# A four-layer graph network on one core: gathered against counted tiles, steps of 50 order places, and gates by chunk

## The chip, the core and the metric

The kernel runs on one core of one Trainium2 chip. The metric is the device time of one execution in microseconds, the median of three runs. The core's engines are TensorE (PE; its weight loads are listed apart as PEld), VectorE (DVE), ScalarE (ACT), GpSimd (POOL) and SyncE (SP). DMAs are issued by SP, ACT and POOL.

## The reference

A graph of 12,500 nodes with 48 features and 400,000 edges, sorted by `dst`, goes through four layers, each followed by a layer norm of x plus the layer's result. Cut to what each layer sums over the edges:

```python
# first layer: a two-stage MLP on every edge, summed at dst
msg = relu(concat(x[dst], x[src], edge_attr) @ W1 + b1) @ W2 + b2
out = segment_sum(msg, dst)
# second layer: sums at dst, scaled by the degrees
agg = segment_sum((x * rsqrt(max(out_deg, 1))[:, None])[src], dst) * rsqrt(max(in_deg, 1))[:, None]
out = relu(where(in_deg > 0, agg, x) @ W.T + b)
# third layer: sums at src, by both ends' degrees
agg = segment_sum(norm[:, None] * x[dst], src);  out = relu(agg @ W.T + b)
# fourth layer: gated messages, summed at src
gate = silu(edge_attr_40 @ W1.T + b1) @ W2.T + b2 + sum(emb[z[src]] * (emb[z[dst]] @ adaptW.T))
msg = gate * x[dst] * (cos_cutoff(distance) * mult[dst])[:, None]
out = layernorm(x + segment_sum(msg, src) / segment_sum(mult[dst], src))
```

## The kernel before

The 400,000 edges are 3,125 tiles of 128 edges (one edge per partition). A group is `GT` = 25 tiles in `NCH` = 5 chunks of `CT` = 5, so there are 125 groups. Nodes are kept as `NB` = 98 blocks of 128. Eight stages follow one another behind barriers: a prologue, then `pass0` to `pass3`, each with an epilogue of its own; the passes are called the first to the fourth layer here. The engines run programs of their own in each stage, in the order written, and meet at semaphores.

**Second layer (`pass1`).** A group's 25 tiles are treated in two ways. The first `ST` = `SC` x 5 = 15 tiles are gathered: POOL fetches the rows of y of the 128 sources by an indirect DMA for each tile (L1086), and PE multiplies them with a one-hot of the destination (L1360). POOL has two buffers (`slot`) and may load group g when PE has finished group g - 2; SP loads the ids for it in between (L1044). The other `DT` = 10 tiles are dense: for each, DVE writes two one-hots (`one_hots`, L1201 and L1202), PE multiplies them to a matrix of counts, source by destination (`build`, L1315), ACT copies it to `adj` (L1071, two buffers in PSUM), and one product of all 98 node blocks with `adj` gives the sums of all dense tiles (`multiply`, L1334). A dense tile covers `WD` = 6 destination nodes a time; a group with a tile that spans more is run through a second body (`bodies`). In the same body the place of each edge in an order by source is found, by counting matmuls (L1320), with DVE between them (`blocks`, L1206, and `counts`, L1211), then a reduction (L1244). `add_sums` (L1160) adds the sums of the body before into `acc`, one instruction for each gathered chunk and each dense tile (3 + 10); only then may the product overwrite its PSUM. In the first `GROUPS[0]` groups DVE also numbers the blocks of the order (L1179, L1181).

**Third and fourth layer (`scatter_pass`, called for layer 2 and 3 as the reference counts).** For each group PE looks the rows of `dst` up by a one-hot from a window of nodes (L1941); ACT (`begin`, L2031 to L2033) and DVE (`take`, L1845 in the third, L1842 in the fourth layer) make the messages chunk by chunk, and POOL scatters them to `order` in memory, 25 indirect DMAs a group (L1758). ACT may refill a chunk when the scatters of the group before from that chunk have landed (`sc[c]`).

The order is cut into `PARTS` = 6 parts of `GROUPS` = 40, 28, 20, 15, 12 and 10 groups. While one part is scattered, the part before it is read back, one step of `RT` = sum(`RB`) = 40 tiles in each group: SP loads four blocks of ten tiles into `ordb` (L1685, each when the block's matmuls of the step before are done), DVE makes one-hots of their places (`block_digits`, L1790), PE sums ten tiles by matmul into one of two PSUM buffers (`block_reduce`, L1905 and L1907), and DVE adds them into `agg` (`block_sums`, L1804). So block b + 2 waits for the sum of block b. In an ordinary reading group DVE's order is: the window one-hots (L1826), the last sum of the step before, then `take` and `block_digits` in turns for each chunk, then the other sums. The first group of a part (`head`) waits for all scatters of the part before, and then runs digits and sums one by one. After the last scatter the remaining steps (9 of the 94 steps of a layer) run alone. The first 40 groups of either layer read nothing; there PE and ACT make the fourth layer's gates from `edge_attr` as jobs of one group each (`jobs`, `some_jobs`), two in each of 39 groups of the third layer (`GATES2`), two in 8 and one in 31 groups of the fourth (`GATES3`), and SP waits for the last of their stores before it loads the first reading group's edges.

In the fourth layer the gate of an edge is scaled and shifted: in the first phase by two DVE instructions on all 25 tiles (L1832, L1835), in reading groups by 25 ACT instructions (`make_gates`, L2021), all ahead of the first chunk's `begin`.

Of the kernel before, what the change touches and what calls it, by code (L numbers as in the profile page):

```python
# [21 lines left out]
NCH = 5  # L22
# [2 lines left out]
SPLIT = 3  # L25
WK = SPLIT * WN
WD = 6
SC = 3
ST = SC * CT
DT = GT - ST  # L30
GE = GT * P
# [13 lines left out]
BANK = 512  # L45
AHEAD = 3
ROUND_BIT = 512
GROUPS = (40, 28, 20, 15, 12, 10)
PARTS = len(GROUPS)
OW = MW + 1  # L50
RB = (10, 10, 10, 10)
LINE = 16
RT = sum(RB)
TEN = RB[0]
RUN = 10
GATES2 = (39, 0, 0)
GATES3 = (8, 31, 78)


class Plan:  # L60
# [40 lines left out]
def bc(ap, shape):  # L101
    return ap.to_broadcast(shape)
# [853 lines left out]
def pass1(nc, pl, a, d, r, ps):  # L956
# [5 lines left out]
    NG, NB, TT, HB = pl.NG, pl.NB, pl.TT, pl.HB  # L962
    MOST = max(pl.steps)
    ADDS = SC + DT
    assert GROUPS[0] == RT
    hacc = ps[0:F, 0:SC * WN].rearrange("p (c n) -> p c n", n=WN)
    cumf = ps[:, BANK:BANK + CT * NB]
    cum = cumf.rearrange("p (t b) -> p t b", b=NB)
# [9 lines left out]
    with Stage(nc, "l1") as s:  # L978
# [118 lines left out]
        def _(dve):  # L1097
# [61 lines left out]
                    more = hacc[:, i, :] if i < SC else packed[:, (i - SC) * WD:(i - SC + 1) * WD]  # L1159
                    v.tensor_tensor(cols, cols, more, ALU.add).then_inc(acc_added, 1)  # L1160

            def group(g, part):
                mine = ids[:, ds(g % 2, 1), :, :].rearrange("p o t k -> p (o t) k")
                dve.wait_ge(ids_in, (g + 1) * 16)
                dve.nop(nofuse=True)
# [9 lines left out]
                v.scalar_tensor_tensor(near[:, :], nodes[:, ST:GT], 16.0, r["dbase"][:, ds(g, 1), :].rearrange("p o t -> p (o t)"), ALU.mult, ALU.subtract).then_inc(self_id, 1)  # L1175
                v.scalar_tensor_tensor(far[:, 0:ST].rearrange("p (c t) -> p c t", t=CT), nodes[:, 0:ST].rearrange("p (c t) -> p c t", t=CT), 4.0,
                                       bc(base4[:, ds(g, 1), :].rearrange("p o c -> p c o"), [P, SC, CT]), ALU.mult, ALU.subtract).then_inc(self_id, 1)
                if part == 0:
                    v.tensor_tensor(begun[:, :, :], first_tile[0:MOST, :, :], bc(tile_no[0:MOST, ds(g, 1)].rearrange("p (q o) -> p q o", o=1), [MOST, PARTS, NB]), ALU.is_le).then_inc(self_blk, 1)  # L1179
                    dve.wait_ge(self_blk, g + 1)  # L1180
                    v.tensor_reduce(block_no[:, :, ds(g, 1)].rearrange("p q o -> p (q o)"), begun[:, :, :], AX, ALU.add).then_inc(blk_ready, 1)  # L1181
# [7 lines left out]
                with dve.Fori(0, bodies) as k:  # L1189
# [8 lines left out]
                    def one_hots(first, end):  # L1198
                        for t in range(first, end):
                            dve.wait_ge(built, w * DT + t + 1)  # L1200
                            v.tensor_scalar(hlo[:, t % BUILT, :], r["iota_row_bf"][:, :], lo_d[:, t:t + 1], None, ALU.is_equal)  # L1201
                            v.tensor_scalar(okey[:, t % BUILT, :], iota_key[:, :], key[:, 1, t:t + 1], None, ALU.is_equal).then_inc(okey_ready, 1)  # L1202
# [7 lines left out]
                        dve.wait_ge(cum_ready, w * NCH + c + 1)  # L1210
                        v.tensor_tensor(prod[:, c, :, :], cum, hot[:, c, :, :], ALU.mult).then_inc(cum_read, 1)  # L1211

                    one_hots(0, 4)
                    blocks(0)
                    blocks(1)
                    one_hots(4, 7)
                    counts(0)
                    blocks(2)
                    one_hots(7, 10)
                    counts(1)  # L1220
                    add_sums(w)
                    blocks(3)
# [35 lines left out]
                dve.wait_ge(self_shift, last * 2 + 3)  # L1258

            dve.wait_ge(lone_set, len(batches))  # L1260
            for part in range(PARTS):
                if part == 1:
                    dve.wait_ge(blk_ready, RT)
                    tens = block_no[:, :, :].rearrange("p q (b k) -> p (q b) k", k=TEN)
                    v.tensor_scalar(first_of[:, :], tens[:, :, 0], float(MW), None, ALU.mult).then_inc(first_found, 1)
                    dve.wait_ge(first_found, 1)
                    for q in range(PARTS):
                        mine = slice(q * len(RB), (q + 1) * len(RB))
                        v.scalar_tensor_tensor(blk[:, q, 0:len(RB), 0:TEN], tens[:, mine, :], float(MW), bc(first_of[:, mine].rearrange("p (b o) -> p b o", o=1), [MOST, len(RB), TEN]), ALU.mult, ALU.subtract)
                        v.tensor_scalar(blk[:, q, len(RB), 0:len(RB)], first_of[:, mine], float(-MW), None, ALU.add).then_inc(blk_made, 1)  # L1270
                    dve.wait_ge(blk_made, PARTS)
                    dve.sem_inc(blk_ready, 1)
                with dve.Fori(pl.begin[part], pl.begin[part] + GROUPS[part]) as g:
                    group(g, part)
            with dve.Fori(NG - 1, NG) as g:
                _bodies, _before, last = load_bodies(dve, "dve", pl, r, g)
                add_sums(last + 1)
# [2 lines left out]
        def _(pe):  # L1280
# [24 lines left out]
            def group(g, slot):  # L1305
                bodies, before, _last = load_bodies(pe, "pe", pl, r, g)
                with pe.Fori(0, bodies) as k:
                    w = before + k

                    def build(first, end):  # L1310
                        for t in range(first, end):
                            pe.wait_ge(okey_ready, w * DT + t + 1)
                            pe.wait_ge(taken, w * DT + t + 1)
                            for h in range(2):
                                done = t_.matmul(pair[t % 2][:, h, :], hlo[:, t % BUILT, :], okey[:, t % BUILT, h * HB * WD:(h + 1) * HB * WD], start=True, stop=True)  # L1315
                            done.then_inc(built, 1)

                    def count_on(c, tri):

                        return t_.matmul(cumf, tri[:, :], hot[:, c, :, :].rearrange("p t b -> p (t b)"), start=False, stop=False, skip_group_check=True)  # L1320

                    def before_chunk(c):
                        pe.wait_ge(hot_ready, w * NCH + c + 1)
                        if c == 0:
                            pe.wait_ge(cum_read, w * NCH + 1)
                        count_on(c, earlier).then_inc(cum_ready, 1)

                    def behind_chunk(c):
                        pe.wait_ge(cum_read, w * NCH + c + 2)
                        count_on(c, notearlier).then_inc(rank_done, 1)  # L1330

                    def multiply(first, end):
                        for b in range(first, end):
                            done = t_.matmul(packed, r["yhm"][:, b, :], adj[:, b, :], start=(b == 0), stop=(b == NB - 1))  # L1334
                        return done

                    build(0, 4)
                    before_chunk(0)
                    build(4, 7)
                    behind_chunk(0)  # L1340
                    before_chunk(1)
                    build(7, DT)
                    behind_chunk(1)
                    before_chunk(2)
                    pe.wait_ge(taken, w * DT + DT + 2)
                    pe.wait_ge(acc_added, w * ADDS + ADDS + 1)
                    multiply(0, 20)
                    behind_chunk(2)
                    before_chunk(3)
                    multiply(20, 40)  # L1350
                    behind_chunk(3)
                    before_chunk(4)
                    multiply(40, 60)
                    behind_chunk(4)
                    multiply(60, NB).then_inc(packed_ready, 1)
                    pe.wait_ge(ohe_ready, w + 1)
                    for c in range(SC):
                        pe.wait_ge(gat[c], (g + 1) * 16 * CT)
                        for j in range(CT):
                            done = t_.matmul(hacc[:, c, :], rows[:, slot, c * CT + j, :], ohe[:, c * CT + j, :],  # L1360
                                             start=(j == 0), stop=(j == CT - 1))
                        done.then_inc(row_free, 1)
                    pe.wait_ge(row_free, (w + 1) * SC + SC)
                    pe.wait_ge(packed_ready, w + 2)
                    pe.sem_inc(acc_ready, 1)
                pe.sem_inc(group_done, 1)
# [203 lines left out]
def scatter_pass(nc, pl, a, d, r, ps, layer):  # L1570
# [41 lines left out]
    with Stage(nc, f"l{layer}") as s:  # L1612
# [278 lines left out]
        def _(pe):  # L1891
# [7 lines left out]
            def block_reduce(n, b):  # L1899
                pe.wait_ge(ohs_ready, n * len(RB) + b + 1)  # L1900
                pe.wait_ge(ord_in[b], (n + 1) * 16)
                pe.wait_ge(blk_in, (n + 2) * 16)
                slots = load_slots(pe, "slot", r, blk, n, b)
                pe.wait_ge(agg_added, n * STEP + b + STEP)
                t.matmul(red[b % 2], none[:, 0:P], none[:, :], start=True, stop=False, skip_group_check=True)  # L1905
                for k in range(TEN):
                    done = t.matmul(red[b % 2][:, ds(slots[k], MW)], ohs[b][:, k, :],  # L1907
                                    ordb[b][:, k, 0:MW], start=False, stop=False, skip_group_check=True)
                done.then_inc(red_ready, 1)
# [55 lines left out]
        def _(act):  # L1965
# [50 lines left out]
            def group(g, head, reading, end, many):  # L2016
# [22 lines left out]
                if gated and reading:  # L2039
                    act.wait_ge(edge_in, (g + 1) * EDGE)  # L2040
                    act.wait_ge(coef_ready, g + 1)
                    for c in range(NCH):
                        make_gates(c)
                begin(0)
                some_jobs(g - 1, many, 0)
                for c in range(1, NCH):
                    begin(c)
                    clear_look(c - 1)
                    some_jobs(g - 1, many, c)
# [399 lines left out]
```

## Time and profile before

| | us |
|---|---|
| median of three runs | 16471.4 (16469.48 to 16475.32) |
| the profiled execution | 16475.23 |
| its span, first to last instruction | 16473.4 |
| first layer, barrier to barrier | 184 to 4166 |
| second layer | 4234 to 7718 |
| third layer | 7816 to 12047 |
| fourth layer | 12133 to 16384 |

An engine's row of the page gives busy time, share and instructions; the slices cut the span into 40 parts of 412 us, each digit the busy tenths. An indirect DMA's row on POOL is the time that POOL takes to issue it, not that of its transfer; the pause to the next one is listed as idle ("issue"). The granted clock is a share of 2.4 GHz, so 0.50 is 1.2 GHz. A timeline's row has the start in us, the time that a run of like instructions took, the engine, line, operation and tiles, how many, and in brackets how long the engine had been idle before and what ended it.

### The profile page before, as it was taken

How to read it: one execution, taken by the hardware profiler on the slowest of the kernel's cores; microseconds unless marked ns; L12 is line 12 of the kernel's file. 1: busy time of each engine (PE TensorE's matmuls, PEld its weight loads, DVE VectorE, ACT ScalarE, POOL GpSimd, SP SyncE). 2: the span in 40 equal slices, each digit the busy share in tenths (PEclk: the TensorE clock that was granted, in tenths of full speed). 3: DMA queues.
4: the chain of work that ended last, by engine and by line, in shares of the span. 5: the costliest groups of instructions: out<-in, count | busy, mean ns of one | idle time of the engine just before them, and what ended most of it. 6: DMA issues, size and time to landing. Idle time of an engine off the chain costs nothing. (4 is left out here: it accounts for less than half of the span.)

```text
span 16473.4 us, 290124 instructions
## 1 busy us (share of the span) xinstructions
PE 11537.7 (70%) x64352; PEld 9563.9 (58%) x64353; DVE 8747.5 (53%) x19588; ACT 3865.3 (23%) x10408; POOL 11074.6 (67%) x11400
## 2 busy tenths in 40 slices
PE   7887878777666666665888766676765456666666
PEld 6777777777443444444555666566653336565555
DVE  4666666766677666666221444444432234444444
ACT  1111111111222222222444211111123223333331
POOL 4777777777545555554777777777647777777773
PEclk9999999999766666666555555555555555555555
DMA  5444444444111111112444333333233333333331
GB/s 131 101 101 101 101 101 101 102 101 101 49 41 44 44 44 44 46 44 50 129 126 126 94 87 87 84 90 83 76 88 104 97 92 93 91 94 93 92 92 50
DMA packets 1579142, 1406.93 MB, mean 85 GB/s; under 512 B 987004, under 2 KB 1445903, under 8 KB 1574658
## 3 DMA queue, kind: packets, MB, share of 16 engines
q1 hardware_dynamic: 601532, 636.68, 15.4%
q0 software_dynamic: 410000, 462.80, 11.9%
q10 hardware_dynamic: 567508, 306.27, 6.7%
q8 instruction: 42, 0.69, 0.0%
q14 instruction: 60, 0.49, 0.0%
HBM read 984.49 MB, written 420.17 MB: 85 GB/s over the span
## 5 line engine op out<-in xcount | busy, mean ns | idle before, releaser
L1758 POOL DMA_INDIRECT order<-l_msg,l_uring x6250 | 6075.1, 972 | 2029.4 <-issue 1837.8
L547 POOL DMA_INDIRECT l_rows<-btab,l_sd x3125 | 2994.6, 958 | 1127.4 <-issue 1085.9
L1907 PEld LDWEIGHTS ps<-l_ordb,l_ohs 128*128 128x128 f32 x15040 | 3263.6, 331 | 313.8 <-issue 313.8
L1907 PE MATMUL ps<-l_ordb,l_ohs 128*128 128x49 f32 x15040 | 3385.2, 415 | 0.0
L1086 POOL DMA_INDIRECT l_rows<-y,l_sd x1875 | 1816.9, 969 | 1629.0 <-DMA l_sd<-in_sd 1095.4
L688 PE MATMUL ps<-l_rhs,l_lhs 64*128 x6250 | 1422.0, 424 | 667.9 <-DVE l_rows L624 462.1
L688 PEld LDWEIGHTS ps<-l_rhs,l_lhs 64*128 64x128 f32 x6250 | 1350.8, 328 | 729.1 <-issue 729.1
L1905 PE MATMUL ps<-l_none 1*128 1x490 bf16 x752 | 437.9, 582 | 1699.7 <-DVE l_ohs L1790 1148.3
L1071 ACT ACTIVATE l_adj<-ps 128x588 f16<-128x588 f32 x1260 | 784.7, 665 | 2637.5 <-PE ps L1315 2630.3
L703 PEld LDWEIGHTS ps<-l_ohe,l_hid 128*128 128x128 f32 x6250 | 1342.8, 332 | 34.6 <-issue 34.0
L703 PE MATMUL ps<-l_ohe,l_hid 128*128 128x32 f32 x6250 | 1359.8, 401 | 0.5 <-ACT l_hid L733 0.5
L733 ACT ACTIVATE l_hid<-l_rows 128x640 f32<-128x640 f32 x625 | 460.4, 737 | 3510.6 <-DVE l_rows L624 3510.6
L1334 PEld LDWEIGHTS ps<-l_adj,yhm 128*96 128x96 f16 x12348 | 933.7, 172 | 546.3 <-DVE acc L1160 408.1
L1315 PE MATMUL ps<-l_okey,l_hlo 128*128 128x294 bf16 x2520 | 681.8, 390 | 808.6 <-DVE l_okey L1202 651.6
L1921 PEld LDWEIGHTS ps<-l_w,l_sil 97*128 97x128 f32 x3750 | 926.0, 329 | 535.1 <-issue 380.4
L1804 DVE TENSOR_TENSOR acc<-acc,ps 128x490 f32 x752 | 500.9, 666 | 1327.5 <-PE ps L1907 1176.2
L1334 PE MATMUL ps<-l_adj,yhm 128*96 128x60 f16 x12348 | 932.3, 246 | 346.8 <-DVE acc L1160 346.8
L1790 DVE TENSOR_TENSOR l_ohs<-ps,l_ordb 128x1280 f32<-128x1280 f32 x752 | 1113.0, 1481 | 72.4 <-DMA l_ordb<-order 72.4
L1845 DVE TENSOR_TENSOR l_prod<-ps,l_esr 128x160 f32<-128x160 f32 x625 | 200.9, 322 | 1783.0 <-ACT l_uring L2033 1758.5
L1905 PEld LDWEIGHTS ps<-l_none 1*128 1x128 bf16 x752 | 74.0, 98 | 1788.4 <-issue 1228.3
L1914 PE MATMUL ps<-l_eat,l_w 80*96 80x384 f32 x1250 | 986.1, 893 | 167.0 <-ACT l_sil L1993 99.3
L1842 DVE TENSOR_TENSOR l_msg<-ps,l_gate 128x245 f32<-128x245 f32 x625 | 256.1, 410 | 1477.3 <-ACT l_uring L2033 1475.5
(317 smaller groups left out, 15493.3 us busy)
## 6 DMA issues: line engine op xcount, KB each, us to landing
l_ordb<-order SPq DMA_DIRECT2D x752, 250.0 KB
l_dstb<-ids SPq DMA_DIRECT2D x250, 600.0 KB
order<-l_msg,l_uring POOLq DMA_INDIRECT x6250
order<-l_zero ACTq DMA_DIRECT2D x125, 775.0 KB
l_eat<-in_ea40P SPq DMA_DIRECT2D x625, 120.0 KB, 2.3
gates<-l_made ACTq DMA_DIRECT2D x625, 120.0 KB
l_gin<-gates SPq DMA_DIRECT2D x125, 600.0 KB
l_rows<-btab,l_sd POOLq DMA_INDIRECT x3125
```

What stands on the lines that cost most here:

```text
L547: pool.indirect_dma_start(rows[:, t, :], None, d["btab"], bass.IndirectOffsetOnAxis(ap=sd[:, t, 0:1], axis=0)).then_inc(gat[c], 16)
L688: last = t.matmul(pre[c % 2][:, j * P:(j + 1) * P], lhs[:, c * CE + j * P:c * CE + (j + 1) * P], window, start=True, stop=True)
L703: last = t.matmul(hacc[:, c, :], hid[:, c * CT + j, :], ohe[:, c * CT + j, :], start=(j == 0), stop=(j == CT - 1))
L1071: nc.scalar.activation(adj[:, :, t * WD:(t + 1) * WD].rearrange("p (h n) d -> p h n d", n=HB), pair[t % 2].rearrange("p h (n d) -> p h n d ...
L1086: pool.indirect_dma_start(rows[:, slot, t, :], None, d["y1"], bass.IndirectOffsetOnAxis(ap=sd[:, slot, t, 0:1], axis=0)).then_inc(gat[c], 16)
L1315: done = t_.matmul(pair[t % 2][:, h, :], hlo[:, t % BUILT, :], okey[:, t % BUILT, h * HB * WD:(h + 1) * HB * WD], start=True, stop=True)
L1334: done = t_.matmul(packed, r["yhm"][:, b, :], adj[:, b, :], start=(b == 0), stop=(b == NB - 1))
L1758: pool.indirect_dma_start(d["order"], bass.IndirectOffsetOnAxis(ap=uring[:, t:t + 1], axis=0), msg[:, t, :], None).then_inc(sc[c], 16)
L1790: v.tensor_tensor(ohs[b][:, :, :], bc(count_row[:, None, :], [P, RB[b], P]), bc(lo, [P, RB[b], P]), ALU.is_equal).then_inc(ohs_ready, 1)
L1907: done = t.matmul(red[b % 2][:, ds(slots[k], MW)], ohs[b][:, k, :], ordb[b][:, k, 0:MW], start=False, stop=False, skip_group_check=True)
L1914: t.matmul(zps, w1[:, :], eat[:, i // NCH, i % NCH, :], start=True, stop=True).then_inc(z_ready, 1)
L1921: done = t.matmul(gps[:, 2 * q * F:2 * q * F + wide], sil[:, i % 2, q * P:(q + 1) * P], w2[:, 0:wide], start=True, stop=True)
```

## The change

- `RB` gets a fifth block of ten tiles: a step of the order is 50 tiles, `RT` = 50; five `ordb` and `ohs` buffers instead of four. The parts become 54, 29, 17, 11, 8 and 6 groups, and 76 steps a layer instead of 94, 5 of them after the last scatter.
- The gate jobs: in the third layer two in each of 19 groups and one in 34, in the fourth one in each of 53.
- In reading groups of the fourth layer ACT makes the five gates of a chunk ahead of that chunk's `begin`, instead of all 25 ahead of the first.
- `SC` = 4: in the second layer 20 tiles of a group are gathered and 5 are dense; the order of DVE's and PE's parts of the body follows, and the numbering of blocks is done in the first 50 groups, in a loop of its own.

```diff
-SC = 3
+SC = 4
-GROUPS = (40, 28, 20, 15, 12, 10)
+GROUPS = (54, 29, 17, 11, 8, 6)
-RB = (10, 10, 10, 10)
+RB = (10, 10, 10, 10, 10)
-GATES2 = (39, 0, 0)
-GATES3 = (8, 31, 78)
+GATES2 = (19, 34, 0)
+GATES3 = (0, 53, 72)
...
-                    one_hots(0, 4)
+                    one_hots(0, 3)
                     blocks(0)
                     blocks(1)
-                    one_hots(4, 7)
+                    one_hots(3, DT)
                     counts(0)
                     blocks(2)
-                    one_hots(7, 10)
                     counts(1)
                     add_sums(w)
...
-            for part in range(PARTS):
-                if part == 1:
...
-                with dve.Fori(pl.begin[part], pl.begin[part] + GROUPS[part]) as g:
-                    group(g, part)
+            with dve.Fori(0, RT) as g:
+                group(g, True)
...
+            with dve.Fori(RT, NG) as g:
+                group(g, False)
...
-                    build(0, 4)
+                    build(0, 3)
                     before_chunk(0)
-                    build(4, 7)
+                    build(3, DT)
                     behind_chunk(0)
                     before_chunk(1)
-                    build(7, DT)
                     behind_chunk(1)
...
-                pe.wait_ge(agg_added, n * STEP + b + STEP)
+                pe.wait_ge(agg_added, n * STEP + b + STEP + (1 if b == 0 and STEP % 2 else 0))
...
                 if gated and reading:
                     act.wait_ge(edge_in, (g + 1) * EDGE)
                     act.wait_ge(coef_ready, g + 1)
-                    for c in range(NCH):
-                        make_gates(c)
+                    make_gates(0)
                 begin(0)
                 some_jobs(g - 1, many, 0)
                 for c in range(1, NCH):
+                    if gated and reading:
+                        make_gates(c)
                     begin(c)
```

## Rows read from the trace of the kernel before

**Rows 1.** The page: engines' busy time, and POOL in 40 slices.
```profile
PE 11537.7 (70%) x64352; PEld 9563.9 (58%) x64353; DVE 8747.5 (53%) x19588; ACT 3865.3 (23%) x10408; POOL 11074.6 (67%) x11400
...
POOL 4777777777545555554777777777647777777773
```

**Rows 2.** Stretches, scatters L1758 alone: stretch, length, busy (count), clock, DMA share, GB/s.
```profile
7827.50:8081.80 254.30, 193.32 (x201) 0.50 0.47 131
8114.70:9118.30 1003.60, 724.64 (x750) 0.50 0.44 125
9118.30:9158.50 40.20, 24.14 (x25) 0.50 0.24 69
9190.30:11859.40 2669.10, 2029.14 (x2100) 0.50 0.32 86
12158.90:12461.20 302.30, 220.75 (x226) 0.50 0.45 127
12461.20:13442.40 981.20, 752.57 (x750) 0.50 0.34 96
13509.10:16195.90 2686.80, 2033.72 (x2100) 0.50 0.34 91
```

**Rows 3.** Timelines of POOL, DVE and PE, one body of the second layer.
```profile
6012.79 0.97 POOL L1086 DMA_INDIRECT l_rows<-y,l_sd  x1 [8.22 <-DMA l_sd<-in_sd]
...
6030.61 0.95 POOL L1086 DMA_INDIRECT l_rows<-y,l_sd  x1 [0.31 <-issue]
...
6012.21 0.26 DVE L1201 TENSOR_SCALAR l_hlo<-iota_row_bf,l_lo_d 128x128 bf16<-128x128 bf16 x1
...
6012.67 0.25 DVE L1201 TENSOR_SCALAR l_hlo<-iota_row_bf,l_lo_d 128x128 bf16<-128x128 bf16 x1
...
6019.65 3.68 DVE L1160 TENSOR_TENSOR acc<-acc,ps 48x32 f32 x13
...
6023.38 1.81 PE L1334 MATMUL ps<-l_adj,yhm 128*96 128x60 f16 x20 [2.67 <-DVE acc L1160]
```

**Rows 4.** Stretches of the second layer, rank reduction L1244 alone, columns as above.
```profile
4299.10:5439.40 1140.30, 110.69 (x41) 0.68 0.17 42
5439.40:7705.90 2266.50, 226.81 (x84) 0.67 0.18 44
```

**Rows 5.** Stretch of the third layer's tail: PE, PEld, DVE, ACT, POOL, clock, DMA, GB/s.
```profile
11868.00:12046.40 178.40, 178.15 (x756) 159.75 (x756) 71.13 (x71) 0.00 (x0) 0.00 (x0) 0.50 0.18 46
```

**Rows 6.** Timelines of PE, DVE and ACT, fourth layer, behind a part's first group.
```profile
14406.37 0.58 PE L1905 MATMUL ps<-l_none 1*128 1x490 bf16 x1 [7.49 <-DVE l_ohs L1790]
...
14426.03 0.63 PE L1941 MATMUL ps<-l_win,l_oht 96*128 x10
...
14436.29 0.58 PE L1905 MATMUL ps<-l_none 1*128 1x490 bf16 x1 [7.50 <-DVE l_ohs L1790]
...
14428.67 0.67 DVE L1804 TENSOR_TENSOR acc<-acc,ps 128x490 f32 x1 [0.30 <-issue]
...
14424.26 8.05 ACT L2021 ACTIVATE l_gate<-l_gin,l_cwa,l_cwg 128x48 f32 x25 [11.18 <-DVE l_cwa L1818]
```

**Rows 7.** Timelines of DVE and POOL, a group of the fourth layer's first phase.
```profile
12928.77 1.41 DVE L1832 TENSOR_TENSOR l_gate<-l_gin,l_cwg 128x1200 f32<-128x1200 f32 x1 [0.28 <-issue]
...
12929.43 1.59 POOL L1758 DMA_INDIRECT order<-l_msg,l_uring  x1 [0.30 <-issue]
```

**Rows 8.** Timelines behind first groups of parts: fourth layer's POOL, third layer's PE, ACT, POOL.
```profile
14403.89 0.97 POOL L1758 DMA_INDIRECT order<-l_msg,l_uring  x1 [3.78 <-ACT l_uring L2033]
...
10075.60 2.00 PE L1941 MATMUL ps<-l_win,l_oht 96*128 x25
...
10081.69 0.58 PE L1905 MATMUL ps<-l_none 1*128 1x490 bf16 x1 [4.09 <-DVE l_ohs L1790]
...
10076.54 0.20 ACT L2033 ACTIVATE l_uring<-uidx 128x5 int32 x1
...
10080.04 0.97 POOL L1758 DMA_INDIRECT order<-l_msg,l_uring  x1 [0.31 <-issue]
```

More of the change, by code:

```diff
@@ L964, in pass1 @@
     ADDS = SC + DT
-    assert GROUPS[0] == RT
+    assert RT <= GROUPS[0]
     hacc = ps[0:F, 0:SC * WN].rearrange("p (c n) -> p c n", n=WN)
@@ L1160, in add_sums, with group @@
                     v.tensor_tensor(cols, cols, more, ALU.add).then_inc(acc_added, 1)
-            def group(g, part):
+            def group(g, numbering):
                 mine = ids[:, ds(g % 2, 1), :, :].rearrange("p o t k -> p (o t) k")
@@ L1177, in group @@
                                        bc(base4[:, ds(g, 1), :].rearrange("p o c -> p c o"), [P, SC, CT]), ALU.mult, ALU.subtract).then_inc(self_id, 1)
-                if part == 0:
+                if numbering:
                     v.tensor_tensor(begun[:, :, :], first_tile[0:MOST, :, :], bc(tile_no[0:MOST, ds(g, 1)].rearrange("p (q o) -> p q o", o=1), [MOST, PARTS, NB]), ALU.is_le).then_inc(self_blk, 1)
@@ L1260, in _ @@
             dve.wait_ge(lone_set, len(batches))
-            for part in range(PARTS):
-                if part == 1:
[L1263 to L1272, printed above, removed]
-                with dve.Fori(pl.begin[part], pl.begin[part] + GROUPS[part]) as g:
-                    group(g, part)
+            with dve.Fori(0, RT) as g:
+                group(g, True)
+            dve.wait_ge(blk_ready, RT)
+            tens = block_no[:, :, :].rearrange("p q (b k) -> p (q b) k", k=TEN)
+            v.tensor_scalar(first_of[:, :], tens[:, :, 0], float(MW), None, ALU.mult).then_inc(first_found, 1)
+            dve.wait_ge(first_found, 1)
+            for q in range(PARTS):
+                mine = slice(q * len(RB), (q + 1) * len(RB))
+                v.scalar_tensor_tensor(blk[:, q, 0:len(RB), 0:TEN], tens[:, mine, :], float(MW), bc(first_of[:, mine].rearrange("p (b o) -> p b o", o=1), [MOST, len(RB), TEN]), ALU.mult, ALU.subtract)
+                v.tensor_scalar(blk[:, q, len(RB), 0:len(RB)], first_of[:, mine], float(-MW), None, ALU.add).then_inc(blk_made, 1)
+            dve.wait_ge(blk_made, PARTS)
+            dve.sem_inc(blk_ready, 1)
+            with dve.Fori(RT, NG) as g:
+                group(g, False)
             with dve.Fori(NG - 1, NG) as g:
```

## The prediction

> **What bounds the kernel now.** I read the busy line of the page and its 40 slices first. No engine is full: TensorE 70%, GpSimd 67%, VectorE 53%, so a bound has to be looked for stage by stage; the row of GpSimd shows the stages, at 7 tenths in the first and the last two, at 5 in the second [rows 1]. Then the stretches of the scatter line L1758, in which 25 instructions are one group. In the third layer 84 reading groups take 2669.1 us, 31.78 each, and in the fourth 2686.8, 31.99 [rows 2]; two scatters start 1.27 us apart (0.97 busy, 0.30 issue), and 25 x 1.27 = 31.75. So GpSimd's issue of scatters is the clock of both layers, although it counts as 76% busy. Where groups take longer, something stalls it: 33.45 with two jobs a group (30 groups, 1003.6 us), 40.2 at the change to reading, 32.71 with one job in the fourth layer (30 groups, 981.2 us) [rows 2].
>
> Behind the last scatter comes a tail with no scatter at all: 178.4 us in which TensorE is busy for 178.15 [rows 5]. It is 9 steps of 4 blocks, so 4.96 us a block of ten tiles.
>
> The second layer is another case. Two ends of its rank reduction L1244 lie 27.81 us apart in the first 41 bodies and 26.98 in the later 84 [rows 4]. Its 15 gathers need 6030.61 - 6012.79 = 17.82 us for 14 steps, 1.273 each, 19.1 us a group, and the first of them waited 8.22 us for its ids [rows 3]. GpSimd is not its bound. A chain is: one-hots of VectorE, builds of TensorE, copies of ScalarE, the sums into acc, and only behind these the long product L1334 [rows 3].
>
> **The second layer: 10 dense tiles become 5, 15 gathered 20.** Up to the product the chain of one body runs from 6012.21 to 6023.38 [rows 3]. Five one-hot pairs at 0.46 (6012.21 to 6012.67) go: 2.3 us. Of 13 sums in 3.68 us, 0.283 each, 4 go: 1.1 us. That is 3.4; but with fewer one-hots VectorE meets the counts of TensorE earlier, and there it waits. I put 0.7 on that, so 2.7 of 3.4 come off. Both ends: 1.1 if the builds set the pace, 3.4 if nothing waits; I take 2.7, near the upper one, as the rows show VectorE without a gap up to there. Bodies then want 26.98 - 2.7 = 24.3 us, and 25.1 while blocks are numbered (now 50 groups instead of 40; that part lies on VectorE).
>
> GpSimd has 20 x 1.273 = 25.46. So the bound changes: a group takes 25.46, the larger of the two. The matmuls of the extra gathered chunk (10 more) lie on TensorE behind the product, where the next body's start leaves room. A body less is needed as well: from the reference's draw of dst one dense tile of group 17 spans seven nodes, more than WD = 6, and with tiles 20 to 24 alone dense none does. Before: 1140.3 + 2266.5 = 3406.8 us for 125 steps [rows 4]. After: 124 x 25.46 = 3157. That is 250, and as GpSimd starts two groups ahead, some 12 more: **262 us**. At 1.26 a gather it is 294, at 1.30 it is 195.
>
> What speaks against it: VectorE slows GpSimd. In the fourth layer's first phase two multiplies with both inputs in SBUF (1.41 us each) stretch a scatter from 0.97 to 1.59 [rows 7]. In the second layer the one-hots run beside the gathers, and the mean step is still 1.273 [rows 3], so its price stands in the sum. The Trainium skill, SBUF — State Buffer, section "SBUF: two separate sides", says that GpSimd is locked out fully while VectorE is in a two-port mode and can write no descriptors. By that the five remaining one-hot pairs would add their 2.3 us to every group; that is a rival below.
>
> **The reading groups: 40 tiles become 50.** A block more is 4.96 us of TensorE in each group [rows 5]. In the fourth layer its chain, where it runs at its own pace (behind a part's first group), is 29.92 from block to block (14406.37 to 14436.29), with 10.26 of it between the lookups (14426.03) and the first block [rows 6]. Five blocks make 34.9, over 31.78: alone this would make TensorE the bound. But all 25 gates come ahead of the first chunk, 8.05 us of ScalarE that end at 14432.3, while VectorE is ready at 14429.34, behind its sum [rows 6]. With five gates (1.6 us) ahead of each chunk the first take starts 3.3 earlier: 29.92 + 4.96 - 3.0 to 3.3 = 31.6 to 31.9, level with GpSimd. I take no loss; the other end is 0.1 x 66 groups = 7 us. In the third layer there are no gates: lookups to first block are 6.1 (10075.60 to 10081.69) [rows 8], and with five blocks 30.9. Covered by 0.9.
>
> A part's first group is worse off, as it waits for all scatters of the part and then runs its blocks one by one. In the fourth layer GpSimd idled 3.78 there, of which 0.30 is issue [rows 8]; plus 4.96, minus 3.3 for the gates: 5.1 instead of 3.5, five parts, **8 us lost**. In the third layer the first slots were written at 10076.74, 3.3 before the scatter at 10080.04 [rows 8]: 4.96 takes this cover away, some 2 us each, **10 us lost**.
>
> **The first phase: 40 groups become 54, and the gate jobs are spread.** Third layer: 39 groups with two jobs become 19, then 34 with one. Before, 30 groups paid 1.68 (50 us) and the change to reading 8.4. The first eight cost nothing (254.3 us, 31.79 each [rows 2]), as GpSimd lags behind there. After, some ten pay: 17. Single jobs have half the work of the pairs and stay under the scatters, and the jobs' last stores no longer hold up the change. **41 us gained** (33 if the 8.4 stays). Fourth layer: nine groups with pairs took 302.3, 16 too much, and 30 single ones 0.93 too much each, the price of VectorE's two gate multiplies [rows 2, 7], 28. After, all 54 pay 0.93: 50. **6 us lost.**
>
> **The tail.** 9 steps of 40 tiles become 5 of 50: 36 blocks become 25, 11 x 4.96 = 54.6 us for each layer, nothing beside them: **109 us gained**. A fifth buffer makes the reloads no tighter. The part boundaries of the first layer move, their number does not: 0. The other stages: 0.
>
> The Trainium skill, TensorE: Matmul & The Clock Gate, Part 1, holds that sustained work releases the clock to its upper level. The tail's row has 0.50 for all of 178.4 us with TensorE busy throughout, that is 1.2 GHz [rows 5]; so a fifth block of the same kind in each step should not change it, and I keep 4.96.
>
> **Sum.** 262 - 8 - 10 + 41 - 6 + 109 = 388. The profiled span is 16473.4, its run 16475.2; 16473.4 - 388 = 16085, the run 16087. The runs' median lies 3.8 under the profiled run: 16471.4 - 388 = 16083.
>
> **Rivals.**
> 1. The second layer keeps a chain that builds or copies set: only the sums' 1.1 a body and the lost body come off, 125 x 1.1 + 27 = 165 instead of 262: 16180. For it: ScalarE's copies take turns with the builds. Against: halving the tiles halves those too. 8%.
> 2. The gates' new order does not help, and TensorE bounds the fourth layer at 34.9: 66 groups x 3.1 = 205 lost: 16290. For it: that VectorE's takes and digits then line up behind each chunk's gates. Against: 1.6 a chunk, and a take with its digits is 1.7. 5%.
> 3. One-hots lock GpSimd out: 25.46 + 2.3 = 27.8 a group, nothing gained in the second layer: 16345. Against: the step of 1.273. 2%.
> 4. Slower than before: in a reading group the third block needs the first one's sum, which VectorE makes only behind the fifth chunk's take, and this waits for GpSimd's own last scatters. Then three blocks, the lookups and the first take stand behind these before GpSimd gets its next slot: about 3 + 15 + 4 = 22 of 31.78 by the rows, covered. If the round were longer than 31.78 by x, it would cost 142x; from x = 2.7, 34.5 a group, the 388 are gone; at 35 it is 16540. 3%.
> 5. The denser blocks lift the clock: the tails' 50 blocks halve, 124 more: 15960. Rows 5 speak against. 2%.
>
> **How the numbers follow.** The forecast has 80%; its own range, by the gather step (1.26 to 1.30), the heads (0 to 8 each) and the level race of TensorE and GpSimd (0 to 30), is 16040 to 16165, to which rival 1 is close. With the outer cases about 8 in 10 lie in 16040 to 16165. A measurement of this kernel tells 0.2%, 33 us, from no change: faster 0.95, same 0.02, slower 0.03.
>
> **What would show it.** Second layer: ends of the rank reduction 25.4 to 25.6 apart, and gathers without a gap; if gaps stay, rival 1. Reading groups: 25 scatters in 31.8 in both layers; 32 and more with idle GpSimd "from ScalarE" means that TensorE took over. Tails: 25 blocks in 124 us each, at a clock of 0.50. Wrong would be above all a gather step over 1.3 us, or first groups of parts that stall by 10 and more.

## The result and the profile after

| us | before | after | difference | forecast |
|---|---|---|---|---|
| median of 8 runs | 16472.2 | 16064.1 (16061.0 to 16068.4) | -408.1 | -388 (16083) |
| span of the profiled execution | 16473.4 | 16059.8 | -413.6 | |
| second layer, barrier to barrier | 3483.0 | 3187.9 | -295 | -262 |
| third layer | 4231.6 | 4153.0 | -78.6 | -86 |
| fourth layer | 4251.2 | 4209.9 | -41.3 | -41 |

The ratio is 0.9752, 95% interval 0.9741 to 0.9762. The forecasts of the third and fourth layer are the sums of their terms (41 + 54.6 - 10, and 54.6 - 6 - 8). The rest of the program is the same to 2 us.

First the page of the changed kernel, its busy line, GpSimd's slices and the granted clock:

```profile
PE 11694.9 (73%) x64362; PEld 9818.5 (61%) x64363; DVE 8453.4 (53%) x17842; ACT 3393.2 (21%) x9473; POOL 11671.9 (73%) x12025
...
POOL 4777777777677777776777777777557777777773
PEclk9999999999855555555555555555555555555555
```

The trough of 5 in GpSimd's second layer [rows 1] is filled: that layer now looks like the others. The groups of the gather line L1086 show why it was a trough (count, then busy us and mean ns of one, then the idle us before it by what ended them), first in the kernel before (4300 to 7700 us):

```profile
L1086 POOL DMA_INDIRECT l_rows<-y,l_sd x1845 | 1786.1, 968 | 1609.3 <-DMA l_sd<-in_sd 1084.5 <-issue 524.8
```

and in the changed kernel (4300 to 7400 us):

```profile
L1086 POOL DMA_INDIRECT l_rows<-y,l_sd x2448 | 2347.0, 959 | 756.5 <-issue 745.7 <-DMA l_sd<-in_sd 10.8
```

1084.5 us of waiting for ids, that is for TensorE to finish older groups, became 10.8; what is left between gathers is issue. One step is (2347.0 + 745.7) / 2448 = 1.263 us. The rank reduction, now L1243, in the stretches that answer to [rows 4]:

```profile
4321.90:5543.10 1221.20, 131.99 (x50) 0.54 0.22 53
5543.10:7409.10 1866.00, 199.64 (x75) 0.54 0.22 53
```

Its ends lie 1221.2 / 49 = 24.9 apart while blocks are numbered, and 1866.0 / 74 = 25.2 later. (In the first thirty groups the bodies draw closer to their gathers, from 51 us behind the first gather's start to 18, hence the smaller figure.) It runs 125 times instead of 126: the second body of group 17 is gone.

The scatter line, now L1756, in stretches that answer to [rows 2] (the first five are of the third layer):

```profile
7533.90:7788.70 254.80, 193.38 (x200) 0.50 0.48 131
7788.70:8188.80 400.10, 289.88 (x300) 0.50 0.45 124
8188.80:9269.40 1080.60, 821.34 (x850) 0.50 0.34 92
9269.40:9303.60 34.20, 24.15 (x25) 0.50 0.44 121
9303.60:10193.50 889.90, 676.43 (x700) 0.50 0.35 94
11787.20:13518.80 1731.60, 1327.87 (x1325) 0.50 0.34 96
13550.70:13587.20 36.50, 24.20 (x25) 0.50 0.46 128
13587.20:14478.30 891.10, 677.79 (x700) 0.50 0.37 99
```

In groups of 25: 8 at 31.85, then 12 at 33.34 (pairs of jobs), 34 at 31.78 (single jobs), a part's first group at 34.2, reading groups at 31.78; no group stands out where reading begins. In the fourth layer 53 groups of the first phase take 32.67, a part's first group 36.5, reading groups 31.83. So five blocks a step leave GpSimd's pace alone.

Last the timeline of TensorE in the changed kernel: the end of one body of the second layer, two first blocks of reading groups in the fourth layer, and a place in the third layer's tail:

```profile
6005.19 1.01 PE L1358 MATMUL ps<-l_ohe,l_rows 128*48 128x32 f32 x10 [1.31 <-DMA l_rows<-y,l_sd]
...
14029.11 0.58 PE L1903 MATMUL ps<-l_none 1*128 1x490 bf16 x1 [4.08 <-DVE l_ohs L1788]
...
14060.55 0.58 PE L1903 MATMUL ps<-l_none 1*128 1x490 bf16 x1 [4.21 <-DVE l_ohs L1788]
...
11592.20 0.58 PE L1903 MATMUL ps<-l_none 1*128 1x490 bf16 x1
11592.72 4.50 PE L1905 MATMUL ps<-l_ordb,l_ohs 128*128 128x49 f32 x20
11598.08 0.58 PE L1903 MATMUL ps<-l_none 1*128 1x490 bf16 x1 [0.87 <-DVE acc L1802]
```

Three things are to be seen. At a body's end TensorE now waits for the gathered rows themselves. The round of the fourth layer is 31.44 here, but that alone doesn't tell whether GpSimd holds it there. And in the tail a block starts 5.88 behind the one before it instead of 4.95, with TensorE waiting for VectorE's sum: this is in no step of the prediction.

### The profile page after: what moved, and what is told of

Read it like the earlier page. It is cut to its first block and busy times, and to the rows that moved or that the text cites. A ratio compares the mean times of both kernels' runs of the same rounds, so it can differ in the third digit from the quotient of the medians.

```text
span 16059.8 us, 283022 instructions
## 1 busy us (share of the span) xinstructions
PE 11694.9 (73%) x64362; PEld 9818.5 (61%) x64363; DVE 8453.4 (53%) x17842; ACT 3393.2 (21%) x9473; POOL 11671.9 (73%) x12025
## 5 line engine op out<-in xcount | busy, mean ns | idle before, releaser
L1756 POOL DMA_INDIRECT order<-l_msg,l_uring x6250 | 6090.5, 974 | 1995.5 <-issue 1846.9
L1905 PEld LDWEIGHTS ps<-l_ordb,l_ohs 128*128 128x128 f32 x15200 | 3298.2, 331 | 317.1 <-issue 317.1
L1905 PE MATMUL ps<-l_ordb,l_ohs 128*128 128x49 f32 x15200 | 3421.1, 415 | 0.0
L1086 POOL DMA_INDIRECT l_rows<-y,l_sd x2500 | 2398.1, 959 | 782.8 <-issue 761.2
L1333 PEld LDWEIGHTS ps<-l_adj,yhm 128*96 128x96 f16 x12250 | 1057.7, 193 | 435.4 <-DVE acc L1160 292.7
L1939 PE MATMUL ps<-l_win,l_oht 96*128 x6250 | 511.2, 242 | 1043.5 <-DVE l_oht L1824 964.4
L1333 PE MATMUL ps<-l_adj,yhm 128*96 128x30 f16 x12250 | 1049.1, 239 | 209.4 <-DVE acc L1160 209.4
L1919 PE MATMUL ps<-l_w,l_sil 97*128 97x96 f32 (+1 forms) x3750 | 860.0, 401 | 357.6 <-ACT l_made L1998 357.6
L1939 PEld LDWEIGHTS ps<-l_win,l_oht 96*128 96x128 bf16 x6250 | 395.1, 130 | 1166.4 <-issue 1165.2
L1824 DVE TENSOR_TENSOR l_oht<-ps,l_dstb 96x640 bf16<-96x640 f32 x1250 | 936.2, 812 | 112.5 <-issue 54.2
L1071 ACT ACTIVATE l_adj<-ps 128x588 f16<-128x588 f32 x625 | 390.9, 663 | 2732.3 <-PE ps L1314 2731.7
```

Source lines behind the costliest of these rows:

```text
L1086: pool.indirect_dma_start(rows[:, slot, t, :], None, d["y1"], bass.IndirectOffsetOnAxis(ap=sd[:, slot, t, 0:1], axis=0)).then_inc(gat[c], 16)
L1756: pool.indirect_dma_start(d["order"], bass.IndirectOffsetOnAxis(ap=uring[:, t:t + 1], axis=0), msg[:, t, :], None).then_inc(sc[c], 16)
L1824: v.tensor_tensor(oht[:, chunk_edges(c)], bc(nid[:, c:c + 1], [WK, CE]), dstb[:, ds((g % 2) * GE + c * CE, CE)], ALU.is_equal).then_inc(oh ...
L1919: done = t.matmul(gps[:, 2 * q * F:2 * q * F + wide], sil[:, i % 2, q * P:(q + 1) * P], w2[:, 0:wide], start=True, stop=True)
L1939: done = t.matmul(look[c][:, j, :], oht[:, c * CE + j * P:c * CE + (j + 1) * P], win[:, ds((w % 2) * SET + c * LW, LW)], start=False, stop ...
```

## The experiments

Each experiment edits the changed kernel unless it says otherwise; the granted clock of the third and fourth layer is 0.50 in all of them.

**Is the second layer a part by itself?** Its old division alone comes back.

```diff
-SC = 4
+SC = 3
...
-                    one_hots(0, 3)
+                    one_hots(0, 4)
...
-                    one_hots(3, DT)
+                    one_hots(4, 7)
...
+                    one_hots(7, 10)
```

TensorE's builds go back to 0 to 4, 4 to 7 and 7 to 10 in the same way.

> The changed kernel with the second layer alone put back to 15 gathered and 10 dense tiles (and the old order of its body). Theory: the second layer is a part by itself and takes its old 3483 us again instead of 3188, plus about 8 because 50 groups instead of 40 number blocks on VectorE, which bounds it again (0.83 each): 16064 + 295 + 8 = 16367. Later layers unchanged to 5 us, at a granted clock of 0.50. Rival: part of the 413 us that the spans differ by in the other layers hangs on the second layer (its granted clock fell from 0.67 to 0.54): then the third or fourth layer moves by more than 10 us.

16353.9 us: the second layer took 3487.8, the third 4153.1, the fourth 4204.5, which is 5.4 less than in the changed kernel. The theory holds; it was 13 high in the time. The second layer's 295 are its own, and the other two layers keep theirs.

**What bounds the second layer now?** Five of twenty gathers are left out.

```diff
-                for c in range(SC):
+                for c in range(SC - 1):
                     if behind:
...
-                        pe.wait_ge(gat[c], (g + 1) * 16 * CT)
+                        pe.wait_ge(gat[min(c, SC - 2)], (g + 1) * 16 * CT)
```

The matmul's rows are taken from chunk min(c, SC - 2) as well, so the second layer's sums are not the reference's.

> The changed kernel with the 5 gathers of the fourth gathered chunk left out of every group; TensorE takes the third chunk's rows for them, so the second layer's sums are not the reference's. All other work stays, so the body's own pace shows. Theory (GpSimd is the bound, the chain over the five dense tiles would run at 24.3): ends of the rank reduction 24.3 apart, 125 x 0.95 = 119 less: 15945. Rival (the chain has become as slow as the gathers): 25.2 apart, 16064. If the chain is much shorter, say 23, 125 x 2.25 = 281 less: 15783.

15946.7 us, 117 less, 114 of it in the second layer (3074.3). Its rank reduction, in stretches:

```profile
4320.80:5518.90 1198.10, 132.28 (x50) 0.54 0.19 50
5518.90:7299.30 1780.40, 199.67 (x75) 0.53 0.20 50
```

That is 1198.1 / 49 = 24.45 with numbering and 1780.4 / 74 = 24.06 without. So the body's own pace is about 1.1 under the gathers' 25.2, and GpSimd is the bound, if by little. The prediction's 24.3 for the shortened body was 0.2 high, its 25.1 with numbering 0.65 high.

**Does the gates' order matter?** All 25 gates come first again.

```diff
-                    make_gates(0)
+                    for c in range(NCH):
+                        make_gates(c)
...
-                    if gated and reading:
-                        make_gates(c)
                     begin(c)
```

> The changed kernel with all 25 gates of a reading group ahead of the first chunk again. Theory: TensorE's round of five blocks is 31.44 us in the changed kernel, just under GpSimd's 31.8; with the old order the first take comes 3.0 to 3.3 later, the round is 34.4 to 34.7, and 66 groups lose 2.6 to 2.9 each, five first groups 3.3 each: 16064 + 190 to 210 = 16254 to 16274, with GpSimd waiting in every reading group of the fourth layer. Rival (the order does not matter, as takes and digits line up behind each chunk's gates anyway): 16064.

16253.1 us, 189 more. The stretch of 27 groups of scatters in the fourth layer, and from the timeline a row of GpSimd and one of TensorE:

```profile
13589.50:14527.60 938.10, 653.41 (x675) 0.50 0.35 92
```

```profile
14006.52 0.96 POOL L1756 DMA_INDIRECT order<-l_msg,l_uring  x1 [3.25 <-ACT l_uring L2031]
...
14009.05 0.58 PE L1903 MATMUL ps<-l_none 1*128 1x490 bf16 x1 [7.53 <-DVE l_ohs L1788]
```

34.74 a group. TensorE waits 7.5 for the first one-hot instead of 4.1 to 4.2, and GpSimd for its slot once a group. The second of the prediction's rivals named this price (66 x 3.1 = 205) but gave it to the change; it is what the change's reordering avoids.

**How level are TensorE and GpSimd in the reading groups?** The clearing matmul is made twice.

```diff
-                t.matmul(red[b % 2], none[:, 0:P], none[:, :], start=True, stop=False, skip_group_check=True)
+                for _ in range(2):
+                    t.matmul(red[b % 2], none[:, 0:P], none[:, :], start=True, stop=False, skip_group_check=True)
```

> The changed kernel with the clearing matmul ahead of each block made twice: 0.51 us more TensorE in each block, 2.55 in each step of five. Theory (TensorE's round is level with GpSimd's): fourth layer 31.44 + 2.55 = 34.0, 66 groups lose 2.2 each, 143; third layer 30.9 + 2.55 = 33.45, 66 groups lose 1.65, 109; ten first groups and ten tail steps lose 2.55 each, 51; 16064 + 303 = 16367. Rival (the round has over 2.6 us to spare, and only looks like 31.4 because GpSimd holds it back): only the 51, 16115.

16228.9 us, 165 more: between the two. The timeline of this kernel gives the price of the edit, and two stretches of the scatters the groups (third layer, then fourth):

```profile
14122.70 4.50 PE L1906 MATMUL ps<-l_ordb,l_ohs 128*128 128x49 f32 x20
14127.13 0.99 PE L1904 MATMUL ps<-l_none 1*128 1x490 bf16 x2
14128.06 4.50 PE L1906 MATMUL ps<-l_ordb,l_ohs 128*128 128x49 f32 x20
```

```profile
9338.70:10219.80 881.10, 652.23 (x675) 0.50 0.35 91
13656.90:14548.50 891.60, 653.50 (x675) 0.50 0.36 97
```

A block is now 14128.06 - 14122.70 = 5.36 long, so the edit costs 0.41, not 0.51, and 2.05 a step. The groups are 32.63 and 33.02, and TensorE sets them. Without the 2.05 its own rounds are 30.6 and 31.0: 1.2 and 0.8 under GpSimd's 31.8. Both theories were off: there is a reserve, but it is small. The 31.44 read above is a round that GpSimd holds back.

**Five blocks against four.** Steps of 40 places come back, with the old parts and gate jobs; 20 gathered tiles and gates by chunk stay.

```diff
-GROUPS = (54, 29, 17, 11, 8, 6)
+GROUPS = (40, 28, 20, 15, 12, 10)
-RB = (10, 10, 10, 10, 10)
+RB = (10, 10, 10, 10)
-GATES2 = (19, 34, 0)
-GATES3 = (0, 53, 72)
+GATES2 = (39, 0, 0)
+GATES3 = (8, 31, 78)
```

> The changed kernel with steps of 40 places in four blocks, the old parts and the old gate jobs; 20 gathered tiles and the gates by chunk stay. Theory: the third layer goes back by 78 to 4232. The fourth does not go back by its 41: with four blocks the gates by chunk take its reading groups from 31.99 to 31.8 (84 groups, 14) and first groups of parts from 35.3 to 31.8 (17), so it is 10 over the changed kernel's: 16064 + 78 + 10 = 16152. Rival (the gates' order does nothing for four blocks): 16064 + 78 + 41 = 16183.

16150.0 us. The time is near the theory's 16152, but by luck, as its working was wrong: 31.99 [rows 2] is a mean that has the first groups of parts in it, so these were counted twice, and without that the sum is 16166. Three of the four executions took 16148.5 to 16150.6, so this sum is 16 high, and where these 16 lie stays open: the profiled execution was the fourth, and took 16173. In its trace the fourth layer is 27 longer than in the changed kernel, where the corrected sum has 24 and the theory had 10. The fourth layer's scatters from group 53 to the end:

```profile
13596.90:15892.60 2295.70, 1746.52 (x1800) 0.50 0.33 91
```

72 groups at 31.88, four first groups among them; none but one of these (32.2) is over 31.9. So the first groups' loss is the price of the fifth block alone, and with four blocks the gates by chunk hide what they cost before.

**The first phase of the fourth layer.** ScalarE makes its gates too, chunk by chunk, and VectorE's two instructions on all 25 tiles, a multiply and an addition, go.

```diff
-                if gated and not reading:
...
-                    v.tensor_tensor(gate[:, :, 0:F], gin[:, ds(g % 2, 1), :, :].rearrange("p o t f -> p (o t) f"),
...
-                if gated and reading:
+                if gated:
                     act.wait_ge(edge_in, (g + 1) * EDGE)
...
-                    if gated and reading:
+                    if gated:
                         make_gates(c)
```

> The changed kernel with the gates of the fourth layer's first phase made by ScalarE, chunk by chunk as in the reading groups, instead of by VectorE's two multiplies of 1.41 us. Theory (these two cost each group's scatters 0.87 by stretching one or two of them to 1.59): 54 groups at 31.8 instead of 32.7, 47 less: 16017. Rival (ScalarE, with 8.4 us more in each group beside the jobs, comes late with the slots): groups of 32.7 or more, 16064 and up.

16008.1 us, 56 less than the changed kernel. 53 groups, in its stretch of the scatters:

```profile
11779.40:13466.30 1686.90, 1283.03 (x1325) 0.50 0.35 99
```

31.83 instead of 32.67. The mean scatter is 1283.03 / 1325 = 0.968 instead of 1327.87 / 1325 = 1.002. 25 times the difference is 0.85, the whole of what a group gained, so it is the scatters' own time that fell. The fourth layer got 47.7 shorter, and the theory holds; the other 8 of the 56 lie outside that layer and are not explained.

**Fewer pairs in the third layer, some in the fourth.** The edit is shown against the kernel with ScalarE's gates; the expectation's first words, "the kernel before", mean the changed kernel.

```diff
-GATES2 = (19, 34, 0)
-GATES3 = (0, 53, 72)
+GATES2 = (8, 45, 0)
+GATES3 = (11, 42, 61)
```

> The kernel before with two edits in one: gates by ScalarE in the fourth layer's first phase, and fewer pairs of jobs in the third layer (8 pairs and 45 single, then 11 pairs and 42 single in the fourth). Theory: to the 47 of the gates come 12 groups of the third layer at 31.8 instead of 33.3, 18 less; the 11 pairs in the fourth layer cost at most 0.8 each, 9 more, and nothing where GpSimd lags behind as in the third layer's first eight groups: 16064 - 47 - 18 + 0 to 9 = 15999 to 16008. Rival (pairs cost 1.5 wherever they stand): 16064 - 47 - 18 + 17 = 16016.

16085.8 us, 78 more than with the gates' edit alone: a miss. The third layer gained its 18 (4134.8), but nine groups with pairs in the fourth take 41.8. The timeline of ScalarE, from one of them into the next:

```profile
11965.76 1.70 ACT L2012 ACTIVATE l_gate<-l_gin,l_cwa,l_cwg 128x48 f32 x5 [0.69 <-ACT l_made L1991]
...
11970.09 0.58 ACT L1984 ACTIVATE l_sil<-ps,l_b 96x384 f32<-96x384 f32 x1 [1.43 <-PE ps L1905]
11971.30 0.37 ACT L1991 ACTIVATE l_made<-ps 128x240 f32<-128x240 f32 x1 [0.63 <-PE ps L1912]
...
11972.34 1.70 ACT L2012 ACTIVATE l_gate<-l_gin,l_cwa,l_cwg 128x48 f32 x5 [0.67 <-ACT l_made L1991]
...
11981.74 1.70 ACT L2012 ACTIVATE l_gate<-l_gin,l_cwa,l_cwg 128x48 f32 x5
...
11994.35 1.70 ACT L2012 ACTIVATE l_gate<-l_gin,l_cwa,l_cwg 128x48 f32 x5 [0.67 <-ACT l_made L1991]
```

A chunk's gates stand behind two jobs of the chunk before, in which ScalarE and TensorE wait for each other: 6.58 from chunk to chunk (11972.34 - 11965.76), 12.6 from a group's first chunk to its second. From the fifth chunk to the next group's first it is 9.4 (11981.74 - 11972.34); 12.6, three times 6.58 and 9.4 make the 41.8. So ScalarE's order sets these groups. With VectorE's gates the first nine groups of the fourth layer had taken 302.3 [rows 2]; in the trace these are six of 32.4 and three of 36.1. Pairs and ScalarE's gates together cost the fourth layer 96 against the gates alone (4258.2 to 4162.2).

**The tail.** The two PSUM buffers are taken in turn across steps. The first version was run on top of the kernel with pairs in the fourth layer:

```diff
-                t.matmul(red[b % 2], none[:, 0:P], none[:, :], start=True, stop=False, skip_group_check=True)
+                t.matmul(red[(b + turn) % 2], none[:, 0:P], none[:, :], start=True, stop=False, skip_group_check=True)
...
-            with pe.Fori(NG - READ0, pl.NS) as n:
+            for n in range(NG - READ0, pl.NS):
                 for b in range(len(RB)):
-                    block_reduce(n, b)
+                    block_reduce(n, b, (n - (NG - READ0)) % 2)
```

> The kernel with ScalarE's gates and fewer pairs, and in the tails the two PSUM buffers taken in turn across steps: the changed kernel's five blocks a step make the first block of a step use the buffer of the last block of the step before, and wait 0.87 us for its sum, four times in each tail. Theory: tails of 25 x 4.95 = 124 us without that wait, 3.5 less in each layer, 7 below the kernel without this edit (16004 to 16009 by its forecast, so 15997 to 16002), and no idle time of TensorE within the tail. Rival (the wait was hidden by the sum that ends the tail): the same time as without.

> The changed kernel with ScalarE's gates in the fourth layer's first phase (16008 alone) and with the tails taking the two PSUM buffers in turn; the gate jobs stay at 19 pairs in the third layer and none in the fourth. Theory: each tail loses its four waits of 0.87 and comes to 25 x 4.95 = 124 us from its first block to its last: 7 less, 16001, and TensorE without idle time in the tail. Rival (the tail's end waits for something else): 16008.

16078.9 against 16085.8, and without the pairs 16006.4 against 16008.1. From a tail's first block to its last it is 120.6 in both, where the changed kernel has 122.5: two of four waits are gone, as the edit had left the wait in at every second step. So the traces hold 1.9 a tail, under 4 in all; that the first difference is the theory's 7 is luck.

**Pairs in lots.** On the last kernel (ScalarE's gates, no pairs in the fourth layer, buffers in turn), the third layer's 19 pairs stand in three lots with single jobs between.

```diff
+LOTS2 = ((8, 2), (11, 1), (1, 2), (5, 2), (11, 1), (1, 2), (4, 2), (12, 1))
```

> As the kernel before it in this list, with the third layer's 19 pairs of jobs in lots of 8, 6 and 5, and 11 groups with a single job between two lots, instead of in one row. Theory: the first eight pairs of a row are free because GpSimd has that much work ahead of it (about 8 x 1.5 us), and groups with a single job build it up again: all groups of the third layer's first phase at 31.8, 18 less, 15983. Rival (only the start of the layer has this lead, and it does not come back): the 11 later pairs cost 1.5 each as now, 16001.

15988.1 us. The scatters of the third layer's first phase, 54 groups:

```profile
7532.80:9249.30 1716.50, 1304.52 (x1350) 0.50 0.38 107
```

31.79 a group; all twelve of the dear groups are gone, and 18 us with them. The traces show the lead itself, as the time from ScalarE's writing of a chunk's slots to the chunk's first scatter, the least of a group's five. In the changed kernel it falls from 9.8 us in the second group to 0.8 in the eighth, stays there as long as pairs follow, and is back at 21.8 within four groups of single jobs. In lots it stays over 10 us throughout the second and the third lot.

**All of it.** On the same kernel, the wait is taken out at every step boundary of the tail but the first.

```diff
-                pe.wait_ge(agg_added, n * STEP + b + STEP + (1 if b == 0 and STEP % 2 and not turn else 0))
+                pe.wait_ge(agg_added, n * STEP + b + STEP + (1 if b == 0 and STEP % 2 and not later else 0))
```

> The kernel with ScalarE's gates, the pairs in three lots, and the tails' two PSUM buffers in turn; now the added wait is kept for the first step of a tail alone. In the two kernels of the list before, the edit had left it at the second and the fourth step boundary too, and there the 0.87 us stayed. Theory: 25 blocks start 4.95 apart without exception, so 24 x 4.95 = 118.8 from a tail's first block to its last, against 120.6 in the kernel before it and 122.5 in the changed kernel; 3.7 less in all, 15984. Rival (the sum is needed for something else as well): 120.6 again.

15986.9 us (15982.7 to 15988.5), ratio to the kernel before 0.9707 (0.9690 to 0.9723): the fastest of the kernels that do all the work, by 77 from the changed kernel. From the first to the last block it is 118.72 in either tail, as expected; one boundary of steps in its timeline, where TensorE no longer waits:

```profile
11573.98 0.58 PE L1913 MATMUL ps<-l_none 1*128 1x490 bf16 x1
11574.50 4.50 PE L1915 MATMUL ps<-l_ordb,l_ohs 128*128 128x49 f32 x20
11578.93 0.58 PE L1913 MATMUL ps<-l_none 1*128 1x490 bf16 x1
```

The median moved by 1.2 only, less than its runs differ; that the wait goes is shown by the trace, not by the time.

## Why the prediction was right, and where not

| term | forecast | measured | from |
|---|---|---|---|
| second layer | +262 | +295 | stage |
| third layer, first phase | +41 | +40 | 59.8 over 31.78 a group before, 19.4 after |
| fourth layer, first phase | -6 | -4 | 43 over 31.78 a group before, 47 after |
| first groups, third and fourth layer | -10, -8 | -12, -6 | 2.5 and 4.7 each, 0 and 3.5 before |
| two tails | +109 | +101 | 188.0 to 137.4 each, from the last scatter on |
| sum | 388 | 414 | spans: 413.6 |

**The second layer** went as argued: the chain gave way, and gathers without a gap took over. Two runs show it: without five gathers the layer is 114 faster, with the old division it is 300 slower. The term was mis-sized by the gather step: the group came out at 25.2 instead of 25.46, and the prediction's own "At 1.26 a gather it is 294" is close to the measured 295. Its 1.273, from the 14 steps of one body [rows 3], was right for the kernel before: over the whole layer two gathers of a group lay 0.968 + 0.305 = 1.273 apart there (the 524.8 us of issue above belong to 14 of 15 gathers, those that do not open a group). What it missed is that the gather itself gets shorter as one-hots go: 0.968 and, with the old division back, 0.967 beside ten pairs of one-hots, but 0.959 and, without five gathers, 0.958 beside five. Over 20 gathers that is 0.2 of the 0.26. The layer's ends add nothing: from its first rank reduction to its last it went from 3406.9 to 3111.9, which is the whole 295. The first rival (a chain of builds and copies, 165) needs bodies of 25.9 and more; they want 24.1.

**One-hots and GpSimd.** The third rival fell as a price: with half the one-hots a gather went from 0.968 to 0.959, 0.2 us over 20, not 2.3. But one-hots do slow GpSimd a little. In the trace before, the 686 gathers that ran beside one took 0.997 on average and the other 1189 took 0.953. One such gather, the next one, and the one-hot beside the first one's end, from the timelines of GpSimd and VectorE:

```profile
4424.70 1.14 POOL L1086 DMA_INDIRECT l_rows<-y,l_sd  x1 [0.30 <-issue]
4426.15 0.95 POOL L1086 DMA_INDIRECT l_rows<-y,l_sd  x1 [0.30 <-issue]
...
4425.39 0.47 DVE L1201 TENSOR_SCALAR l_hlo<-iota_row_bf,l_lo_d 128x128 bf16<-128x128 bf16 x1
```

The one-hot took 0.47 where 0.25 is usual, so both were slowed. The Trainium skill, SBUF — State Buffer, "SBUF: two separate sides", has GpSimd locked out, and unable to write descriptors, while VectorE runs in a two-port mode. For these one-hots (bf16, one tensor input) a full lock-out does not show, and whether they ran in such a mode no run tells. The same section counts VectorE's instructions with both inputs in SBUF among those that hold the port against a GpSimd operation that reads SBUF. There the runs agree in kind: taking two such instructions, 2.8 us, out of a group gave 0.84 back. (The prediction calls both of them multiplies; the second is an addition.)

**The reading groups** kept GpSimd's pace, as forecast, and by the reason given: with the old order of the gates they are at 34.74. The forecast's own size was off: it had 31.6 to 31.9 for the fourth layer and 30.9 for the third, and the run with a longer block gives 31.0 and 30.6. For the third layer the prediction's own rows add up to 29.92 - 10.26 + 6.09 + 4.96 = 30.7, not 30.9. The old order costs 34.74 - 31.0 = 3.7, not 3.0 to 3.3. The fourth rival, a round longer than GpSimd's, fell with the groups at 31.78 and 31.83.

**The tails** are the step that failed: "11 x 4.96 = 54.6 us for each layer, nothing beside them". The diff has the cause in one line, the wait of block 0 for one more sum when a step has an odd number of blocks, and I priced it at nothing without naming its cover. In reading groups the lookups are that cover; in the tail there is none: four waits of 0.87, a block start at 5.88 instead of 4.95, 3.7 us in each tail, of the 4.0 that each fell short (54.6 forecast, 50.6 measured). The waits went two by two as the buffers were turned.

**The clock** stayed at 0.50, the 1.2 GHz level, in the changed kernel's tails (11546 to 11671, TensorE busy for 120.78 of 125 us), as [rows 5] had it, and the fifth rival fell with that. The Trainium skill, TensorE: Matmul & The Clock Gate, Part 1, holds that sustained work releases the clock to its upper level; these tails do not show it.

**The sum** came out closer than its terms: the second layer gave 33 more than forecast and the tails 8 less, which partly cancel. That the total is off by only 20 is in part luck.

## What to carry to other kernels

When work is moved from a chain to an engine with idle time, ask whether the work that goes had been slowing that engine: its price, read beside the old work, can be too high. When a ring of two buffers meets an odd count, look for the place where nothing covers the extra wait. Try two edits together before adding their gains: on an in-order engine their waits can queue behind each other.

## What was not expected of the hardware

The granted clock of the second layer fell. All engines in its first stretch, columns as in [rows 5], in the kernel before:

```profile
4299.10:5439.40 1140.30, 711.75 (x6483) 465.85 (x6482) 817.05 (x2749) 255.25 (x410) 581.75 (x600) 0.68 0.17 42
```

and in the changed kernel:

```profile
4321.90:5543.10 1221.20, 896.72 (x7743) 649.00 (x7743) 852.15 (x2609) 152.87 (x245) 927.57 (x964) 0.54 0.22 53
```

TensorE is busier, 73% for 62%, and its clock lower; part of the busier is the lower clock itself, as each matmul takes longer. With the old division alone the stretch has 0.68 again, and without five gathers but with the same matmuls it is 0.54, so the five added gathers are not the cause. The levels are 1.2 and 2.4 GHz, so the layer now spends far less time at the upper one. From 5600 to 7400 us the builds took 431 ns each instead of 392 and the gathered tiles' matmuls 269 instead of 235, which costs little here, as GpSimd is the bound. What in the mixture of matmuls lowers the clock wasn't tried.
